# A first attention stage that splits its probabilities before it turns them, and turns them by DMA instead of TensorE

**Profiler page.** How to read it: one execution, slowest core, us unless ns; L and a number is a source line. 1 busy time by engine, 2 the same in 40 slices (tenths; PEclk the granted TensorE clock), 3 DMA queues, 4 the chain that set the end, 5 groups by cost and what they waited for, 6 DMA issues and landing times. The chain is left out here.

```text
span 1749.6 us, 36918 instructions
## 1 busy us (share of the span) xinstructions
PE 1566.7 (90%) x14226; PEld 1401.4 (80%) x14226; DVE 1223.7 (70%) x2519; ACT 914.7 (52%) x1610; POOL 528.5 (30%) x681
## 2 busy tenths in 40 slices
PE   3999999999981899999599998999989999899995
PEld 3888888888871899999488887888878888788874
DVE  3688888888883888888446566666566665766655
ACT  3555555555542666665355545555455554555533
POOL 0154545445453444444211112211122111211121
PEclk8899999999995899999699999999999999999997
DMA  3121222122112655552223241223412325122330
GB/s 109 32 71 36 74 68 60 48 66 74 56 38 79 218 166 158 168 167 83 64 40 66 55 92 40 57 60 59 89 40 54 63 56 92 40 47 46 61 74 24
DMA packets 207562, 130.88 MB, mean 75 GB/s; under 512 B 152222, under 2 KB 195871, under 8 KB 207264
## 3 DMA queue, kind: packets, MB, share of 16 engines
q1 hardware_dynamic: 197984, 103.27, 24.4%
q0 software_dynamic: 9408, 25.27, 4.0%
HBM read 65.21 MB, written 29.44 MB: 54 GB/s over the span
## 5 line engine op out<-in xcount | busy, mean ns | idle before, releaser
L1736 ACT ACTIVATE c_prob<-c_ps_s,c_nmax 128x128 f32<-128x128 f32 (+7 forms) x64 | 74.5, 1164 | 201.4 <-DVE c_nmax L2005 201.3
L2081 DVE TENSOR_TENSOR c_hl<-c_sq,c_hh 128x512 fp32r<-128x512 f32 x128 | 88.3, 690 | 78.9 <-ACT c_hh L1776 78.9
L1863 PE MATMUL c_ps_o<-c_vh,c_pth 128*128 128x256 f16 x544 | 123.4, 275 | 16.3 <-issue 10.7
L1864 PE MATMUL c_ps_o<-c_vl,c_pth 128*128 128x256 f16 x544 | 122.9, 273 | 0.0
L90 PE MATMUL c_ps_s<-c_xh,c_eh 128*128 128x512 f32 (+3 forms) x320 | 120.4, 376 | 2.8 <-DVE c_el L2021 1.5
L2005 DVE TENSOR_REDUCE c_nmax<-c_ps_s 128x1 f32<-128x128 f32 (+7 forms) x64 | 81.9, 1287 | 55.2 <-PE c_ps_s L1853 55.2
L1683 POOL TENSOR_TENSOR c_ve<-c_mv,g_eps 128x1 f32<-128x1 f32 x64 | 27.4, 428 | 296.8 <-DVE c_mv L2075 296.8
L92 PE MATMUL c_ps_s<-c_xh,c_el 128*128 128x512 f32 (+3 forms) x320 | 116.6, 364 | 0.0
L1916 PE MATMUL c_ps_t<-c_th,l_fcT 128*128 128x512 f32 x256 | 103.6, 405 | 14.4 <-ACT c_th L1758 14.4
L91 PE MATMUL c_ps_s<-c_xl,c_eh 128*128 128x512 f32 (+3 forms) x320 | 116.0, 363 | 0.0
L867 DVE TENSOR_TENSOR a_ptl<-a_ps_t,a_pth 128x512 f16<-128x512 f32 x160 | 102.9, 684 | 18.1 <-ACT a_pth L471 17.5
(11 more groups left out here) (347 smaller groups left out, 5987.7 us busy)
## 6 DMA issues: line engine op xcount, KB each, us to landing
b_w<-in_mw1b_dram SPq DMA_DIRECT2D x39, 514.0 KB
b_xin<-routed SPq DMA_DIRECT2D x39, 258.0 KB, 3.1
a_raw<-in_xT_dram SPq DMA_DIRECT2D x32, 256.0 KB, 3.0
a_rows<-in_x_dram SPq DMA_DIRECT2D x16, 512.0 KB, 4.2
c_x<-x SPq DMA_DIRECT2D x16, 512.0 KB, 4.1
out_dram<-c_r POOLq DMA_DIRECT2D x16, 512.0 KB, 3.4
raw_w<-in_mw_dram SPq DMA_DIRECT2D x8, 512.0 KB, 5.2
routed<-t_pad SPq DMA_DIRECT2D x9, 258.0 KB, 2.8
```

Of the source, the lines that this page charges most:

```text
L1863: pe.matmul(out, pth[u % 2][:, at + t, :], vh[:, t, :], start=t == 0, stop=False)
L1864: pe.matmul(out, pth[u % 2][:, at + t, :], vl[:, t, :], start=False, stop=False)
```

**Timings so far.**

| what | value |
|---|---|
| time, median of 3 runs | 1746.68 us (1745.16 to 1750.88) |
| profiled execution, its own time | 1751.6 us |
| span of its trace | 1749.6 us |
| PE busy | 1566.7 us (90%) |
| weight loads of PE (PEld) busy | 1401.4 us (80%) |
| DVE busy | 1223.7 us (70%) |
| ACT busy | 914.7 us (52%) |
| POOL busy | 528.5 us (30%) |
| HBM traffic over the span | 54 GB/s |

**Task.**

```python
def _L0_attn_ref(hidden_states, Wq, Wk, Wv, Wo, W1, b1, W2, b2):
    initial = hidden_states[:, :CTX_LEN]          # CTX_LEN 256
    remaining = hidden_states[:, CTX_LEN:]
    comp = jax.nn.relu(initial @ W1 + b1) @ W2 + b2
    comp = comp.reshape(B, POOL_OUT, CTX_LEN // POOL_OUT, D).mean(axis=2)   # 64 compressed rows
    remaining_out = _cross_attn(remaining, comp, Wq, Wk, Wv, Wo)            # 16 heads of 16
    initial_out = _causal_self_attn(initial, Wq, Wk, Wv, Wo)
    return jnp.concatenate([initial_out, remaining_out], axis=1)

x = _layernorm(x + _L0_attn_ref(x, ...))
x = _layernorm(x + _L0_ffn_ref(x, ...))    # 8 experts, the best one for each row
x = _layernorm(x + _L1_attn_ref(x, ...))   # causal attention
x = _layernorm(x + _L1_ffn_ref(x, ...))    # hidden width 1024, then spikes
```

**Modification.** The probabilities are split where they lie: ACT copies `prob` to f16 (`ph`), DVE subtracts `ph` from `prob` (`pl`), both in SBUF and 1024 wide, and SP turns each by one DMA transposition into `pth` and `ptl`, which are now double buffered. The eight PE transposes of a unit and the two readings of PSUM by ACT and DVE are gone. The maxima are turned ahead of the output matmuls of unit n rather than at the start of the next round. On DVE the split rows, the queries' low part and the attended tile move to the round behind. Routing steps come one or two rounds later, and `rows`, `pos` and `scattered` have three buffers instead of two. SP's loads are issued once their buffer has been split, between the transpositions, and `masked_keys` directly follows the job that makes the compressed keys.

```diff
-        pth, ptl = sb("pth", [P, 1024], F16), sb("ptl", [P, 1024], F16)
+        ph, pl = ([sb(f"{name}{i}", [P, 1024], F16) for i in range(2)] for name in ("ph", "pl"))
+        pth, ptl = ([sb(f"{name}{i}", [P, 8, P], F16) for i in range(2)] for name in ("pth", "ptl"))
...
-                for _, load, i in sorted(loads, key=lambda entry: entry[0]):
-                    load(i)
...
+                for u in range(UNITS):
+                    loads_till(u - 1)
+
+                    need(sp, pv_ready, u - 1)
+                    sp.wait_ge(ph_done, u + 1)
+                    sp.dma_start(pth[u % 2][:, :, :], ph[u % 2][:, :], transpose=True).then_inc(pth_in[u % 2], 16)
+                    sp.wait_ge(pl_done, u + 1)
+                    sp.dma_start(ptl[u % 2][:, :, :], pl[u % 2][:, :], transpose=True).then_inc(ptl_in[u % 2], 16)
+                loads_till(2 * UNITS)
...
-                            act.wait_ge(t_ready, 2 * n + i + 1)
-                            act.activation(pth[:, 512 * i:512 * i + 512], ps_t[i][:, :], ACT.Copy).then_inc(pth_done, 1)
...
                         act.activation(prob[u % 2][:, :], ps_s[u % 2][:, :], ACT.Exp, scale=float(HD) ** -0.5).then_inc(exp_done, 1)
+
+                        need(act, pth_in[u % 2], 16 * (u // 2))
+                        act.wait_ge(exp_done, u + 1)
+                        act.activation(ph[u % 2][:, :], prob[u % 2][:, :], ACT.Copy).then_inc(ph_done, 1)
...
-                    for j in range(4):
-                        ins = pe.transpose(ps_t[i][:, P * j:P * j + P],
-                                           prob[n % 2][:, 512 * i + P * j:512 * i + P * j + P], c["ident"][:, :])
-                    ins.then_inc(t_ready, 1)
...
+                    u = n + 2
+                    if u < UNITS:
+
+                        pe.wait_ge(max_done, u + 1)
...
+                        pe.transpose(MT, mx[u % 2][:, :], c["ident"][:, :]).then_inc(mt_ready, 1)
...
+                        for got_in, turned, parts_of in ((pth_in, pth, (0, 1, 2)), (ptl_in, ptl, (0, 1))):
+                            pe.wait_ge(got_in[n % 2], 16 * (n // 2 + 1))
+                            for j in range(8):
...
+                                for i in parts_of:
+                                    ins = pe.matmul(out, turned[n % 2][:, j, :], val[i], start=turned is pth and i == j == 0,
+                                                    stop=turned is ptl and i == 1, skip_group_check=True)
...
-                            dve.wait_ge(pth_done, 2 * n + i + 1)
-                            dve.tensor_tensor(ptl[:, 512 * i:512 * i + 512], ps_t[i][:, :], pth[:, 512 * i:512 * i + 512], SUB
-                                              ).then_inc(ptl_done, 1)
...
+                for n in range(-2, UNITS + 8):
+                    low_rows(n - 1)
+                    if job_at(n - 1):
+                        low_job(*job_at(n - 1))
+                        if job_at(n - 1)[0] == "compressed":
+                            masked_keys(job_at(n - 1)[1])
+                    if 0 < n <= UNITS:
+                        attended_tile(n - 1)
...
+                        dve.wait_ge(ph_done, u + 1)
+                        need(dve, ptl_in[u % 2], 16 * (u // 2))
+                        dve.tensor_tensor(pl[u % 2][:, :], prob[u % 2][:, :], ph[u % 2][:, :], SUB).then_inc(pl_done, 1)
```

More of the change, by code:

```diff
@@ L189, in turned_counts, with turned_till, job_ahead @@
     return counts
+def turned_till(n):
+    return sum(bool(turned_pieces(i)) for i in range(n))
+def job_ahead(n):
+    for i in range(n - 1, -1, -1):
+        if job_at(i):
+            return job_at(i)
+    return "keys", 0, 0
 def layer0_attention(nc, dr, c, raw_w2, raw_got):
@@ L231, in layer0_attention @@
         rstd = [sb(f"rstd{i}", [P, 1], F32) for i in range(2)]
-        rows = [sb(f"out{i}", [P, 4, ROW], F32) for i in range(2)]
+        rows = [sb(f"out{i}", [P, 4, ROW], F32) for i in range(3)]
         lga, lg = sb("lga", [P, 4, EXPERTS], F32), sb("lg", [P, 4, EXPERTS], F32)
@@ L239, in layer0_attention @@
         pf, pf2 = sb("pf", [P, 4, EXPERTS], F32), sb("pf2", [P, 4, EXPERTS], F32)
-        pos = [sb(f"pos{i}", [P, 4], I32) for i in range(2)]
+        pos = [sb(f"pos{i}", [P, 4], I32) for i in range(3)]
         ps_s = [ctx.enter_context(nc.psum_tensor(f"a_ps_s{i}", [P, 1024], F32)) for i in range(2)]
@@ L262, in sig @@
             return nc.alloc_semaphore("a_" + name)
-        xt_in, rows_got, scattered = ([sig(f"{name}{i}") for i in range(2)] for name in ("xt_in", "rows_got", "scattered"))
+        xt_in, rows_got = ([sig(f"{name}{i}") for i in range(2)] for name in ("xt_in", "rows_got"))
+        scattered = [sig(f"scattered{i}") for i in range(3)]
         xh_done, xl_done = sig("xh_done"), sig("xl_done")
@@ L275, in layer0_attention @@
             sig(n) for n in ("s_ready", "max_done", "mt_ready", "mts_done", "sh_ready", "exp_done"))
-        t_ready, pth_done, ptl_done = sig("t_ready"), sig("pth_done"), sig("ptl_done")
+        ph_done, pl_done = sig("ph_done"), sig("pl_done")
+        pth_in, ptl_in = ([sig(f"{name}{i}") for i in range(2)] for name in ("pth_in", "ptl_in"))
         pv_ready, rs_done, o_done = sig("pv_ready"), sig("rs_done"), sig("o_done")
@@ L318, in weights_load, with loads_till @@
                                  dr["mw2"][e:e + 1, :, :].rearrange("e (c p) n -> p (e c) n", p=P)).then_inc(raw_got, 16)
-                loads = [(BU * b + 2 * k - 7 if k > 1 else BU * b - 13 + 2 * k, block_load, BLOCKS * b + k) for b in range(B) for k in range(BLOCKS)]
+                split_slot = {split_at(n): n for n in range(UNITS)}
+                loads = [(split_slot.get(K - 2, -1 - BLOCKS + K) + 1, block_load, K) for K in range(B * BLOCKS)]
                 loads += [(unit_of(4 * (G - 2) + 3) + 3 if G > 1 else -4, rows_load, G) for G in range(B * GROUPS)]
                 loads += [(9 * i + 4, weights_load, i) for i in range(EXPERTS)]
-                for _, load, i in sorted(loads, key=lambda entry: entry[0]):
-                    load(i)
+                loads.sort(key=lambda entry: entry[0])
+                def loads_till(n):
+                    while loads and loads[0][0] < n:
+                        _, load, i = loads.pop(0)
+                        load(i)
+                for u in range(UNITS):
[6 more added lines that the diff above has]
+                loads_till(2 * UNITS)
             @block.gpsimd
@@ L333, in _ @@
                 split_x(1)
-                for n in range(0, UNITS + 6):
+                for n in range(0, UNITS + 8):
                     job = job_at(n - 1)
@@ L352, in _ @@
                         if t % 4 == 0:
-                            need(pool, scattered[g % 2], 64 * (g // 2))
-                            pool.tensor_copy(rows[g % 2][:, :, D + 1:D + 2].rearrange("p j a -> p (j a)"), c["ids"][:, 4 * g:4 * g + 4]
+                            need(pool, scattered[g % 3], 64 * (g // 3))
+                            pool.tensor_copy(rows[g % 3][:, :, D + 1:D + 2].rearrange("p j a -> p (j a)"), c["ids"][:, 4 * g:4 * g + 4]
                                              ).then_inc(ids_done, 1)
@@ L358, in _ @@
                         pool.nop(nofuse=True)
-                        pool.tensor_scalar(rows[g % 2][:, t % 4, 0:D], r[t % 2][:, :], mv[t % 2][:, 0:1], rstd[t % 2][:, :], SUB, MUL
+                        pool.tensor_scalar(rows[g % 3][:, t % 4, 0:D], r[t % 2][:, :], mv[t % 2][:, 0:1], rstd[t % 2][:, :], SUB, MUL
                                            ).then_inc(x1_done, 1)
@@ L363, in _ @@
                         split_x(K)
-                    g = group_done(n, 6)
+                    g = group_done(n, 8)
                     if g is not None:
@@ L373, in _ @@
                                 out=dr["routed"][:, :],
[L374 to L378, removed]
+                                out_offset=bass.IndirectOffsetOnAxis(ap=pos[g % 3][:, j:j + 1], axis=0),
+                                in_=rows[g % 3][:, j, :], in_offset=None).then_inc(scattered[g % 3], 16)
+                for i in range(3):
+                    pool.wait_ge(scattered[i], 64 * len(range(i, B * GROUPS, 3)))
             @block.scalar
@@ L459, in _ @@
                 split_x(1)
-                for n in range(-1, UNITS + 6):
+                for n in range(-2, UNITS + 7):
                     u = n + 1
[L463 to L468, removed]
-                            act.wait_ge(t_ready, 2 * n + i + 1)
-                            act.activation(pth[:, 512 * i:512 * i + 512], ps_t[i][:, :], ACT.Copy).then_inc(pth_done, 1)
-                    if u < UNITS:
+                    if 0 <= u < UNITS:
                         act.wait_ge(sh_ready, u + 1)
+                        need(act, pl_done, u - 1)
                         act.activation(prob[u % 2][:, :], ps_s[u % 2][:, :], ACT.Exp, scale=float(HD) ** -0.5).then_inc(exp_done, 1)
-                    g = group_done(n, 6)
```

(126 more changed lines are left out.)

37 lines of the change are left out of this document (1 added, 36 removed).

**Estimate beforehand.** PE was taken to bound the kernel at 6.29 us a unit; afterwards DVE's 5.19 us plus 0.35 us idle makes about 5.55 us, 0.74 us less, 59 us over 80 units: 1689 us, range 1660 to 1722 us.

**After the run.** Change in run time: -0.55%.

The changed kernel takes 1738.97 us (median of 6 runs, 1735.06 to 1743.39) against 1749.12 us for the kernel before (median of 6, 1745.16 to 1751.89). The ratio is 0.9945 with a 95% interval of 0.9923 to 0.9967: faster by about 10 us, where 59 us had been forecast. The time lies outside the range that was given.

The account below looks back on a forecast made before the run.

Parts of the forecast that it names:

- DVE would become the bound: First stage: with eight transposes off PE, PE keeps 4.8 us a unit and DVE, at 5.19 us, sets the step.
- 0.35 us of idle time: First stage: DVE, idle 0.95 us a unit before, was left 0.35 us as its waits for ACT's copies go or move.
- the transpositions would land in time and cost nothing: First stage: two a unit take 2.5 us of SP's queue, land 3.0 us after issue, off the critical path.
- The step before: First stage, kernel before: 440 us holding 70 of the 80 units, so 6.29 us a unit.
- DVE's work: First stage: 5.34 us a unit before, only 0.15 us less after the change, so 5.19 us.
- Its new subtraction: First stage, DVE: one subtraction of 1024 at 1223 ns, as in the last stage, replaces two halves of 684 ns.

**Why the prediction was wrong.**

The prediction said that DVE would become the bound at 5.19 us of work and 0.35 us of idle time in every step, that the transpositions would land in time and cost nothing, and that this would save 59 us. The kernel gained 10 us. Two steps failed: the transpositions, put at nothing, cost 22 us, and the idle time of 0.35 us a unit holds inside a batch alone. The main cause of the outcome is twofold: of the 49 us that are missing, 22 are the transpositions', and the other 27 were missing with the transpositions left out too, and lie mostly in the crossings from one batch of 20 units to the next, where VectorE idles for 1.1 to 1.2 us a unit even then.

**The cause that was measured by taking it away: the transpositions are not free.** The prediction put them off the critical path, because in the last stage one lands 3.0 us after its issue and two take 2.5 us of SyncE's queue. With both left out, and TensorE multiplying constant tiles, the kernel took 1716.9 us instead of 1739.0, and the first stage, from first to last exponential, 442.3 us instead of 471.5: 22 us of time, 29 us in the profiled executions, of which that of the changed kernel was its slowest. Issued but not waited for by TensorE, they left it at 1727.0 us. The traffic had been given no size: the DMA share rose from 0.18 to 0.79 over 480 us, which is 0.61 times 480 over 160 transpositions, 1.8 us of all 16 DMA engines for each. The median landing came 3.7 to 3.9 us after issue, the latest 7.9 us. The last stage's 3.0 us is a median over tiles 128 to 1024 wide; the 40 of full width landed there after 3.2 us. It is the waits for late landings that cost inside a batch: nine units of the second and third batch, the eleventh to the nineteenth, took 51.2 and 52.6 us, 47.5 and 47.6 us with the same traffic and no wait on TensorE, and 47.3 and 47.5 us without transpositions. The timeline of the changed kernel shows one:

```profile
352.64 1.97 SPq L354 DMA_TRANSPOSE a_ptl<-a_pl  x1
...
353.32 0.28 PE L636 MATMUL a_ps_s<-a_kmh,a_qh 64*128 64x256 f32 x2
...
356.12 0.76 PE L764 MATMUL a_ps_o<-a_vc,a_pth 128*128 128x34 bf16 x24
...
359.14 0.57 PE L764 MATMUL a_ps_o<-a_vc,a_ptl 128*128 128x34 bf16 x16 [2.26 <-DMA a_ptl<-a_pl]
...
360.15 0.42 PE L636 MATMUL a_ps_s<-a_kml,a_qh 64*128 64x256 f32 x2
360.19 1.02 ACT L498 ACTIVATE a_prob<-a_ps_s 128x1024 f32<-128x1024 f32 x1 [3.07 <-PE a_ps_s L680]
```

The low part was issued at 352.64 us, and PE could read it only at 359.14 us, after 2.26 us of idling; the next exponential waited 3.07 us. The Trainium skill, "DMA: Bandwidth & Descriptors", section on latency and other measured facts, has 261 GB/s for a DMA transposition, measured on one kernel; an estimate from that page, for 262,144 bytes, is 1.0 us. The trace does not agree, with 1.8 us of engine time each; the measurement decides.

**The step before was read wrongly, but this cost only 3 us.** The prediction divided 440 us by 70 units and got 6.29 us. The groups from which the 70 came had been counted from 80 to 500 us, though they are labelled 80 to 520 us, and the busy times had been taken from 80 to 520 us. The exponentials give (513.7 - 36.3) / 79, which is 6.04 us, or 73 units in 440 us. The same 70 divided DVE's work, so that the error nearly cancels: DVE's 373.6 us are 5.13 us a unit and not 5.34, 4.98 us are left of it after the change, and with the 0.35 us the step would have been 5.33 us, 0.71 us less than before instead of 0.74. That is 57 us over 80 units, and a forecast of about 1691 us.

**DVE's work was right, and its idle time only inside a batch.** DVE was busy for 390.3 us of the stage, 4.94 us a step, where the forecast redone above gives 4.98. Its new subtraction took 1247 ns, forecast 1223. But the mean step was 471.5 / 79, 5.97 us, so that DVE idled for 1.03 us of it and not for 0.35. Inside the first batch the step went from 6.50 to 5.28 us, with DVE busy for 5.08 us of it and idle for 0.20, less than forecast; in the next two batches it idled for 0.32 and 0.57 us a unit. That DVE and not PE sets this step rests on an estimate: with eight filling transposes more, about 1.16 us a unit, PE was busy without a gap and the nine units took 53.4 us, so that PE alone would need some 43 us of the 47.5. In the three crossings (eleven units from the last of a batch on) it idled for 1.4 to 1.6 us a unit, and without the transpositions still for 1.1 to 1.2 us.

**The crossings between batches got slower, and the prediction did not part them from the rest.** Eleven units took 63.6 us and now take 72.0, 71.8 and 69.7 us. Without the transpositions they still took 67 us. Of the 5.62 us in which PE was busy per unit there, the change took 1.16, and the clock no longer stays up: its mean in a crossing went from 1.00 to 0.74, 0.74 and 0.83, and remained at 0.80 to 0.85 with the transpositions left out. Matmuls at the lower clock can be told by their durations. The instructions that touch `a_ch`, before and after, ns as min/median/max:

```profile
L90 PE MATMUL a_ps_t<-a_ch,k_wkh x16: 269/277/278, 58.6 to 424.7; 128*128 128x64 f32 x16
```

```profile
L90 PE MATMUL a_ps_t<-a_ch,k_wkh x16: 269/401/402, 57.3 to 422.1; 128*128 128x64 f32 x16
```

The median of the same matmul went from 277 to 401 ns. What this costs was measured only with PE's work filled up again: in one such kernel, without transpositions, the three crossings took 65.4, 69.6 and 73.7 us with 0, 14 and 21 us at the lower clock. Without filling and transpositions, crossings with 20 and with 27 us at the lower clock took the same 67 us, so that there it is not the clock alone that sets their length; what sets it stays open. Giving the clock back by work without a result bought nothing: eight filling transposes per unit brought it from 0.74 to 0.95 in the first crossing and the crossing from 72.0 to 66.8 us, but nine units inside a batch then took 53.4 us each time instead of 47.5, 51.2 and 52.6, and the kernel took 1741.6 us. The Trainium skill, "TensorE: Matmul & The Clock Gate", section on HAM oscillation, describes a kernel in which each wait for a DMA lets the clock fall, so that the next matmuls run slowly. Here the trace agrees in part: after the wait of 2.26 us above, the score matmuls took 0.42 us instead of 0.28. But most of the time at the lower clock, about 97 of 132 us, remained where no landing was waited for.

**The sum.** At the step seen inside a batch without transpositions, 47.2 / 9 or 5.24 us, 79 steps would be 414 us; that is an estimate of what the change could reach. The three crossings add 9 us each over that step, 28 us together, which gives the 442.3 us measured without transpositions. The transpositions add 29 us, and the stage is at 471.5. Open are the division of the 28 us between the lower clock and the order and kind of the work in a crossing, and that of the transpositions' 22 us of time between waiting and traffic. A better order, or landings with one more step of lead, was not tried.

**What to carry to other kernels.**

Price a DMA transposition by the time that it takes of all DMA engines, next to what they already carry in that stage, and give it the landing time of a busy queue (3.9 us in the median and up to 7.9 us here), not that of a quiet one (3.2 us). When work is taken off TensorE, ask also whether the rest will still hold the clock up in every stretch, and give each kind of stretch an idle time of its own: one value for the whole stage hid the crossings. Take the step from first and last of one repeated instruction, never from a window and a count that may not cover the same time.

**What the runs showed of the hardware.**

- A DMA transposition of 128x1024 f16 between two SBUF tiles took about 1.8 us of all 16 DMA engines. In the median it landed 3.2 us after issue in the last stage (3.0 us over tiles of all widths) and 3.7 to 3.9 us at a DMA share of 0.79, where the latest came after 7.9 us.
- TensorE's clock fell to the lower level again and again in the changed kernel, although no idle stretch of TensorE between the first and the last exponential was longer than 2.3 us. Its mean over the stage was 0.86, and 0.89 with no landing to wait for.
- TensorE work worth 1.16 us a unit, with no result, was free or better in the crossings (72.0 to 66.8 us in the first) and cost 0.66, 0.24 and 0.09 us a unit inside the three batches (47.5, 51.2 and 52.6 us to 53.4 us for nine).
- VectorE was busy for 45.7 of 47.5 us over nine units, each of which waits for other engines by semaphores: a gap of 0.20 us a unit.
